# A four-layer graph network on one core: values and queries of the second attention split off a keys-only node stage, statistics operations in two others, and one-hot heads shared anew

**Profiler page.** The page is one execution under the profiler, slowest core; times in us unless marked ns, Lnnn a source line. Parts: engine busy times, 40 slices in busy tenths (PEclk is TensorE's granted clock), DMA queues, the critical chain, the costliest instruction groups (busy, mean ns, idle before and its releaser), DMA issues.

```text
span 6204.9 us, 76108 instructions
## 1 busy us (share of the span) xinstructions
PE 3094.2 (50%) x16560; PEld 2141.3 (35%) x16561; DVE 3128.8 (50%) x6069; ACT 910.2 (15%) x3309; POOL 4318.7 (70%) x4836
## 2 busy tenths in 40 slices
PE   3434355433335711444677748889767533323333
PEld 2333244433324611444333312234434333323333
DVE  8888322232224861333688888861466643352111
ACT  1121000000001000000255535540000032210000
POOL 1787777767777776777377739960577777736774
PEclk9965555555555555565899979999676565555566
DMA  1202111121122512333344421111344433321112
GB/s 55 64 20 66 42 48 48 48 30 26 26 21 53 117 20 48 80 81 80 68 128 127 125 53 57 57 34 34 108 129 128 105 94 98 98 46 47 51 51 42
DMA packets 240597, 411.76 MB, mean 66 GB/s; under 512 B 93253, under 2 KB 119346, under 8 KB 240434
## 3 DMA queue, kind: packets, MB, share of 16 engines
q0 software_dynamic: 132896, 235.87, 16.9%
q1 hardware_dynamic: 107642, 175.23, 9.7%
HBM read 363.52 MB, written 47.30 MB: 66 GB/s over the span
## 4 chain that ended last, share of the span: by engine, by line
POOL 50%; issue 29%; DVE 10%; PE 6%; DMA 2%; DVEq 2%; POOLq 1%; ACT 0%; SPq 0%; ACTq 0%; PEldq 0%
POOL work L657 38%; POOL rec_by_dst L618 6%; POOL rec_by_src L618 4%; DVE acc L1287 2%; PE ps L1973 1%; POOL idx_slot L652 1%; PE ps L1975 1%; PE ps L1766 1%; DVE work L784 1%; DVE work L1275 1%; DVE work L830 1%; DVEq L377 1%; PE ps L1758 0%; POOL node L694 0%; DVEq L1287 0%
## 5 line engine op out<-in xcount | busy, mean ns | idle before, releaser
L657 POOL DMA_INDIRECT work<-t_v,idx_slot x1248 | 1265.5, 1014 | 366.3 <-issue 332.2
L1701 PE MATMUL ps<-work 128*128 128x128 f32 (+1 forms) x2496 | 661.2, 448 | 713.1 <-DMA work<-t_v,idx_slot 365.7
L657 POOL DMA_INDIRECT work<-t_h,idx_slot x832 | 807.9, 971 | 240.1 <-issue 222.0
L1701 PEld LDWEIGHTS ps<-work 128*128 128x128 f32 x2496 | 588.8, 331 | 762.1 <-issue 738.2
L886 DVE TENSOR_TENSOR work<-rec_d,iota_f 128x1024 f32<-128x1024 f32 (+1 forms) x208 | 254.9, 1226 | 648.0 <-PE ps L1701 458.1
L886 DVE TENSOR_TENSOR work<-rec_s,iota_f 128x1024 bf16<-128x1024 f32 x104 | 127.5, 1226 | 800.2 <-PE ps L1701 799.6
L618 POOL DMA_INDIRECT rec_by_src<-sc_rec_s,sc_idx x400 | 427.9, 1070 | 115.6 <-issue 106.4
L657 POOL DMA_INDIRECT work<-t_xl,idx_slot x416 | 408.9, 983 | 120.1 <-issue 111.0
L618 POOL DMA_INDIRECT rec_by_dst<-sc_rec_d,sc_idx x400 | 408.3, 1021 | 115.6 <-issue 106.7
L657 POOL DMA_INDIRECT work<-t_k,idx_slot x416 | 402.2, 967 | 120.1 <-issue 111.0
L1920 PE MATMUL ps<-big,work 128*128 x832 | 394.0, 617 | 148.6 <-DVE work L1231 141.1
(11 more groups left out here) (381 smaller groups left out, 6092.6 us busy)
## 6 DMA issues: line engine op xcount, KB each, us to landing
work<-relT_by_dst SPq DMA_DIRECT2D x156, 256.0 KB
rows_of_h_by_position<-work SPq DMA_DIRECT2D x52, 512.0 KB
work<-rows_of_h_by_position SPq DMA_DIRECT2D x52, 512.0 KB
work<-t_v,idx_slot POOLq DMA_INDIRECT x1248
work<-relT_by_src SPq DMA_DIRECT2D x52, 256.0 KB
work<-dloT_by_src SPq DMA_DIRECT2D x52, 256.0 KB
work<-t_h,idx_slot POOLq DMA_INDIRECT x832
work<-loT_src SPq DMA_DIRECT2D x50, 256.0 KB
```

The source lines that it names most:

```text
L657: nc.gpsimd.indirect_dma_start(landing[:, h * HU + k, 0:width], None, table, bass.IndirectOffsetOnAxis(ap=idx_slot[:, h * HU + k:h * HU + ...
L1701: ins = M.matmul(psum_blocks[:, ds(b, 1), 0:width], oh[:, s, :], ring[:, h * HU + k, 0:width].unsqueeze(1), start=False, stop=False)
```

**Starting point.**

| what | number |
|---|---|
| median of three, us | 6216.45 |
| profiled execution, us | 6206.58 (span 6204.9) |
| busy, us (share): GpSimd | 4318.7 (70%) |
| VectorE | 3128.8 (50%) |
| TensorE matmul | 3094.2 (50%) |
| ScalarE | 910.2 (15%) |
| chain that ended last: gathers, L657 | 38% |
| n2: last sum added (L1178) to first gather | 2983.34 to 3043.23 |
| n3: last sum added (L1386) to first gather | 5504.33 to 5608.91 |
| VectorE, one operation on 128x640 in n3 | 0.82 |

**Reference program.**

```python
h = jnp.maximum(_layernorm(x), 0.0)          # ahead of each layer: stages n0, n1, n2, n3
def transformer_conv(x, src, dst, Wq, bq, Wk, bk, Wv, bv, Ws, bs, H, C, concat):
    q, k, v = (x @ W + b).reshape(n, H, C)   # for each of the three
    alpha = einsum('ehc,ehc->eh', q[dst], k[src]) / sqrt(C)
    p = exp(alpha - segment_max(alpha, dst)[dst])
    out = segment_sum(p[:, :, None] * v[src], dst) / segment_sum(p, dst)
    ...
    return out + x @ Ws + bs
h1 = relu(transformer_conv(h, ..., 4 heads of 128, concat))   # sweeps L2A (scores), L2C (values)
x = x + transformer_conv(h1, ..., 2 heads of 128, mean)       # stage n2b; sweeps L2D, L2F
h = relu(_layernorm(x)); hn = _layernorm(h) * gamma + beta    # stage n3
agg = segment_sum((hn * rsqrt(deg_out)[:, None])[src], dst)   # sweep L3
x = x + concat([hn, agg * rsqrt(deg_in)[:, None]]) @ W.T + b  # stage n4
```

**Change tried.**

1. L2C: of the 32 heads of a half, ScalarE makes 20, VectorE 6 and GpSimd 6 (ScalarE takes head 3 of tiles 1 and 3, and head 0 of tiles 6 and 7).
2. n2b computes only k for the table; h1 stays in acc. The gathers of L2D start when k is stored, q is computed after that, and v with the skip term is computed in L2D, two blocks per group of 32 tiles (ScalarE copies the block out of acc first).
3. n2 and n3 take mean and variance with bn_stats and bn_aggr for all 25 blocks, and ScalarE normalises block by block with scale and shift. The gathers of L2A and L3 wait for the table alone.
4. The skip term is added to x, and the roots of the degrees are taken, ahead of L2F.

```diff
+        BY_ACT = (1, 3)
+        OTHERS = [k for k in range(HU) if k not in BY_ACT]
...
-                sp.dma_start(table_rows(t_k2, i), kv[:, :, 0:256]).then_inc(ph("n2b_table"), 16)
-                sp.dma_start(table_rows(t_v2, i), kv[:, :, 256:512]).then_inc(ph("n2b_table"), 16)
-                sp.wait_ge(ph("n2b_table"), i * 32 + 32)
+                sp.dma_start(table_rows(t_k2, i), kv[:, :, 256 * (i % 2):256 * (i % 2) + 256]).then_inc(ph("node_rows"), 16)
...
+            def values_out(i, blocks):
+                sp.wait_ge(ph("node_filled"), FILLED["late"] + i + 1)
+                sp.sem_inc(s_gate, 1)
+                sp.dma_start(t_v2[ds(i * 2 * P, blocks * P), :].rearrange("(b p) f -> p b f", p=P),
+                             kv[:, 0:blocks, 256:512]).then_inc(ph("v2_table"), 16)
+                sp.wait_ge(ph("v2_table"), i * 16 + 16)
+                sp.sem_inc(ph("node_stored"), 1)
+
...
+            with sp.Fori(1, G) as i:
+                for h in range(S4):
+                    rel_row_l2d(i, h)
+                    if h == 1:
+                        values_out(i - 1, 2)
+            values_out(G - 1, NB - 2 * (G - 1))
...
             gate(ph("xl_table"), 32)
             gathers("L1C", 1, t_xl, 140, ring140)
-            gate(ph("n2_table"), 16 * CH)
-            gate(ph("stage_free"), FREE["n2"])
+            gate(ph("node_rows"), ROWS["n2"] + 16 * CH)
             gathers("L2A", 1, t_h2, F, ring)
...
-                    gate(ph("L2C_product"), m * HU + k + 1)
-                    nc.gpsimd.tensor_scalar(ohw[:, k % 4, 3 * P:4 * P], iota_f[:, :], relw[:, s, k, 0:1],
-                                            relw[:, s, k, 4:5], ALU.is_equal, ALU.mult).then_inc(ph("L2C_helped"), 1)
...
+                    if k == 4 and nxt:
+                        gate(ph("L2C_product"), m * HU + 4)
                         tile_weights(*nxt)
+                    if k in OTHERS:
+                        gate(ph("L2C_product"), m * HU + k + 1)
+                        nc.gpsimd.tensor_scalar(ohw[:, k % 4, 3 * P:4 * P], iota_f[:, :], relw[:, s, k, 0:1],
+                                                relw[:, s, k, 4:5], ALU.is_equal, ALU.mult).then_inc(ph("L2C_helped"), 1)
...
-            gate(ph("n2b_table"), 32 * CH)
+            gate(ph("node_rows"), ROWS["n2b"] + 16 * CH)
             gate(ph("stage_free"), FREE["n2b"])
             gathers("L2D", 1, t_k2, 256, ring256)
             gate(ph("scored"), SCORED["L2D"])
+            gate(ph("v2_table"), 16 * G)
             gathers("L2F", 1, t_v2, 256, ring256)
-            gate(ph("n3_table"), 16 * CH)
-            gate(ph("stage_free"), FREE["n3"])
+            gate(ph("node_rows"), ROWS["n3"] + 16 * CH)
             gathers("L3", 1, t_h3, F, ring)
...
+            def statistics(stage, wait=None):
+
+                for b in range(NB):
+                    if wait is not None:
+                        dve.wait_ge(ph("node_normed"), wait + b + 1)
+                    flow.did(V.bn_stats(bst[:, b, :], (x if wait is None else h_all)[:, b, :]))
+                dve.wait_ge(ph("flow"), flow.start + flow.n)
+                for b in range(NB):
+                    flow.did(V.bn_aggr(mean_var[:, b, :], bst[:, b, :]))
+                dve.wait_ge(ph("flow"), flow.start + flow.n)
+                link(V.tensor_scalar(dev, mean_var[:, :, 1], 1e-5, None, ALU.add))
+                dve.sem_inc(ph("node_stats"), 1)
...
+                link(V.reciprocal(inv, dev))
+                link(V.scalar_tensor_tensor(shift, mean_var[:, :, 0], -1.0, inv, ALU.mult, ALU.mult))
+                dve.sem_inc(ph("node_stats"), 1)
...
-                    if k % 2 == 0 and k < HU - 2:
+                    if k in (0, 2):
...
-                s = Steps(dve, ph("node_dve"), i, N2B, DONE["n2b"])
                 for b in range(CB):
-                    dve.wait_ge(ph("n2b_mm"), (i * CB + b) + 1)
-                    if b == 0:
-                        dve.wait_ge(ph("node_stored"), STORED["n2b"] + i + 1)
...
-                    s.did(V.scalar_tensor_tensor(q2[:, ds(i * CB + b, 1), :], pa[:, 0:256].unsqueeze(1), ROOTD, bl2[:, 0:256].unsqueeze(1),
-                                                 ALU.mult, ALU.add))
-                    s.did(V.tensor_tensor(kv[:, b, 0:256], pa[:, 256:512], bl2[:, 256:512], ALU.add))
-                    s.did(V.tensor_tensor(kv[:, b, 256:512], pb[:, 0:256], bl2[:, 512:768], ALU.add))
-                    V.tensor_tensor(s2[:, ds(i * CB + b, 1), :], pb[:, 256:384].unsqueeze(1), bl2[:, 768:896].unsqueeze(1),
+                    n = i * CB + b
+                    dve.wait_ge(ph("n2b_mm"), n + 1)
+                    if b == 0 and i >= 2:
+                        dve.wait_ge(ph("node_stored"), STORED["n2b"] + i)
+                    V.tensor_tensor(kv[:, b, 256 * (i % 2):256 * (i % 2) + 256], ps[:, 6 * (n % 2), 0:256], bl2[:, 256:512],
                                     ALU.add).then_inc(ph("n2b_evac"), 1)
                 dve.wait_ge(ph("n2b_evac"), i * CB + CB + 2)
                 dve.sem_inc(ph("node_filled"), 1)
-                s.end()
             dve.sem_inc(ph("stage_free"), 1)
+            for n in range(NB):
+                dve.wait_ge(ph("n2b_mm"), NB + n + 1)
+                V.scalar_tensor_tensor(q2[:, n, :], ps[:, 4 + n % 4, 0:256], ROOTD, bl2[:, 0:256], ALU.mult, ALU.add).then_inc(ph("n2b_evac"), 1)
+            dve.wait_ge(ph("n2b_evac"), 2 * NB + 2)
+            dve.sem_inc(ph("n2b_ready"), 1)
+
+            def late_values(i, n):
+                dve.wait_ge(ph("late_mm"), i * 2 + n + 1)
+                if n == 0:
+                    dve.wait_ge(ph("node_stored"), STORED["late"] + i)
+                V.tensor_tensor(kv[:, n, 256:512], ps[:, 4 + n, 0:256], bl2[:, 512:768], ALU.add)
+                V.tensor_tensor(s2[:, ds(i * 2 + n, 1), :], ps[:, 4 + n, 256:384].unsqueeze(1), bl2[:, 768:896].unsqueeze(1),
+                                ALU.add).then_inc(ph("late_evac"), 1)
+
+            def late_filled(i, blocks):
...
+            with dve.Fori(0, G - 1) as i:
+                for h in range(S4):
+                    scores_l2d(i, h, (i, h + 1) if h < S4 - 1 else (i + 1, 0))
+                    if h % 2:
+                        late_values(i, h // 2)
+                late_filled(i, 2)
...
+            link(V.tensor_tensor(x[:, :, :], x[:, :, :], s2, ALU.add))
+            dve.wait_ge(ph("deg_root"), 1)
+            link(V.reciprocal(sums[:, :, 2], sums[:, :, 1]))
+            link(V.reciprocal(sums[:, :, 3], sums[:, :, 0]))
             each_half(dve, mix)
             dve.wait_ge(ph("closed"), CLOSED["L2F"])
             link(V.tensor_tensor(x[:, :, :], x[:, :, :], psum_blocks, ALU.add))
...
+            statistics("n3")
+            statistics("n3b", NORMED["n3"])
+            for i in range(CH):
+                part = slice(i * CB, (i + 1) * CB)
+                dve.wait_ge(ph("node_normed"), NORMED["n3b"] + (i + 1) * CB)
+                link(V.tensor_tensor(hn_all[:, part, :], hn_all[:, part, :], rows3[:, 0:1, :].to_broadcast([P, CB, F]), ALU.mult))
+                link(V.tensor_tensor(hn_all[:, part, :], hn_all[:, part, :], rows3[:, 1:2, :].to_broadcast([P, CB, F]), ALU.add))
+                dve.sem_inc(ph("n3_rows"), 1)
...
+                link(V.tensor_tensor(msg_all[:, part, :], hn_all[:, part, :], bc(sums[:, part, 2], F), ALU.mult))
                 dve.sem_inc(ph("node_filled"), 1)
...
+            link(V.tensor_tensor(x[:, :, :], x[:, :, :], rows3[:, 2:3, :].to_broadcast([P, NB, F]), ALU.add))
...
+            def root(stage):
+                act.wait_ge(ph("node_stats"), VARS[stage] * 2 + 1)
+                A.activation(dev, dev, ACT.Sqrt).then_inc(ph("node_root"), 1)
+                act.wait_ge(ph("node_stats"), VARS[stage] * 2 + 2)
+
+            def norm(stage, i, to, what, x_):
+                for b in range(i * CB, (i + 1) * CB):
+                    A.activation(to[:, b, :], x_[:, b, :], what, bias=shift[:, b:b + 1], scale=inv[:, b:b + 1]).then_inc(ph("node_normed"), 1)
+
+            def keep_h2(i):
+                act.wait_ge(ph("node_normed"), NORMED["n2"] + (i + 1) * CB)
+                act.sem_inc(ph("node_filled"), 1)
                 act.wait_ge(ph("node_turned"), TURNED["n2"] + i + 2)
                 A.activation(h2T[:, i * CN:(i + 1) * CN], psf[:, 0:CN], ACT.Copy).then_inc(ph("node_hT"), 1)
+
+            root("n2")
+            norm("n2", 0, h_all, ACT.Relu, x)
+            for i in range(CH):
+                if i + 1 < CH:
+                    norm("n2", i + 1, h_all, ACT.Relu, x)
+                keep_h2(i)
...
-                    for hd in range(1, 3):
+                    for hd in (0,) * (k >= HU - 2) + (1, 2) + (3,) * (k in BY_ACT):
...
+            def late_in(i, n):
+                act.wait_ge(ph("late_evac"), i * 2 + n + 1)
+                A.activation(late_h[:, n, :].unsqueeze(1), acc[:, ds(i * 2 + n, 1), :], ACT.Copy).then_inc(ph("late_in"), 1)
...
+            root("n3")
```

(148 more changed lines are left out.)

115 lines of the change are left out of this document (45 added, 70 removed).

**Estimate beforehand.** The prediction took TensorE to bound n2b, GpSimd L2C and VectorE n3, with n2's gathers waiting for TensorE. Gains of 92 + 40 + 57 + 18 = 207 us gave about 6010 us, between 5965 and 6075.

**Outcome.** The kernel now needs 3.1% less time.

| | before | after |
|---|---|---|
| median, us | 6213.43 (6209.75 to 6219.58, 4 runs) | 6024.6 (6015.64 to 6025.6, 4 runs) |
| ratio | | 0.9692 (95%: 0.9675 to 0.9709) |
| profiled execution's span, us | 6204.9 | 6023.8 |
| busy: GpSimd, VectorE, TensorE, ScalarE, us | 4319, 3129, 3094, 910 | 4221, 3066, 3004, 997 |

The account below looks back on a forecast made before the run.

Parts of the forecast that it names:

- the split of the node stage n2b: Stage n2b, bound by TensorE: with k alone, L2D's gathers start about 107 us earlier; net gain 92 us.
- 15 us lost in the sweep: L2D: q needs 43 us before the first score, the ring holds some 41 us of gathers; 15 us counted lost.
- The late v blocks: L2D: v blocks add 65 to 130 us to TensorE's 375 of 546; the sweep stays at its gathers' pace.
- The risk named as the strongest: L2D: late v work makes TensorE the limit at 15 us a half, adding 240: 6250 us; slower given 0.02.
- n3: Node stage n3: VectorE is the whole 104 us up to the first gather; it comes to 47, gain 57 us.
- n2: Node stage n2: TensorE stays in the way of the scores, but gathers no longer wait for it; gain 18 us.
- The step that failed: L2C: GpSimd's eight heads are the limit; with six, TensorE sets the pace at 435 to 445 us, gain about 40.

**Why the prediction was right in total and wrong in one step.**

The kernel went from 6213.4 to 6024.6 us. It was forecast at 6010, with a range of 5965 to 6075. In order of time the parts spoken of are the node stage n2, the score sweep L2A, the value sweep L2C, the node stage n2b, the score sweep L2D, the value sweep L2F and the node stage n3. A half is eight tiles of 128 edges, and a sweep has 52 of them.

**The main cause is the split of the node stage n2b, as forecast.** It was forecast at 92 us net: the stage was to compute k alone, so that the first gather of L2D comes 107 us earlier, less 15 us lost in the sweep. The trace has the stage 108 us shorter up to that gather and the sweep 9 us longer, and with the stage put back whole the kernel took 6117.3 us, ratio 0.9843 against 0.9692, so the split is worth 94 us of 189 (99 by the trace). Two parts were told apart. With the gathers made to wait for q the kernel took 6047.2 us, and stage and sweep together were 32 us longer, so the early start is worth about 32 us and the v and skip work that left the stage, by difference, about 67.

**The late v blocks fitted into the sweep, as forecast.** TensorE was busy 393 of 550 us in the sweep, with them and with the rest of q. With q done before the gathers, the sweep with the v blocks took 533.3 us from first to last gather, against 531.2 before, so it keeps the pace of its gathers. The risk named as the strongest, 15 us a half with late blocks at the low clock, did not come. The granted clock was 0.87 in this sweep, against 0.62 before; what the blocks would cost at 0.62 no run shows.

**n3 and n2 came out close to their terms.** n3 was forecast at a gain of 57 us and gave 59.5 (104.6 to 45.1 us from the closing sum to the first gather), n2 at 18, without a sum, and gave 23.3 (59.9 to 36.6). No run took these two stages apart. In n3 the closeness is in part luck. The forecast of 47 us names two passes of statistics at 12 us, two of normalising at 8 and five chunks of scaling at 2.6. With 12 us for each pass they are 53 us before the last sum and the store, with 12 for both they are 41, and no overlap is named. The 45.1 us of the trace are 3.7 for the last sum, 7.9 for the first statistics, 9.7 for the first normalising, 3.3 up to the second one (its statistics ran beside the first normalising), 2.1 until the first chunk could be scaled, 13.9 for the scaling beside the rest of the normalising, and 4.5 for the store and the start of the gathers. The normalising was longer than the 8 us forecast, and overlap that the forecast does not name made up for it.

**The step that failed is L2C: a gain of 40 us was forecast because GpSimd was taken for its limit; it gave 18.** The prediction read eight weighted one-hots ("heads") of 1.03 us on GpSimd as the pace of a half, and let TensorE take over at 435 to 445 us. GpSimd was not the limit. With its two heads per half given back to it, L2C took 459.9 us, as without them (458.9). With the operation for two heads that had left VectorE put back instead, it took 477.6 us, as before the change (477.3), and the kernel 6035.8 us against 6024.6. So what held L2C was that one of VectorE's four head operations of a half. Whether its 0.42 us of load or its place in the order of VectorE's work counts was not told apart: with one more such operation taken off VectorE, L2C stayed at 460.7 us.

The two engines' loads were close, 438 us on GpSimd and 401 on VectorE of 478, and busy time alone pointed at the wrong one. VectorE also waits for its own previous addition to acc, 45 us in all; with it the two stand at 446 and 438, which is still no proof. The trace of the kernel before held a sign against GpSimd: TensorE (PE) and its weight loads (PEld) hardly waited for GpSimd's heads (L717), and far longer for VectorE's (L1275). Who waited for whom, us in total, times, longest:

```profile
PEld ps L1940 <- DVE work L1275: 220.0, 195, 10.8
PE ps L1940 <- DVE work L1275: 50.2, 51, 1.0
PEld ps L1940 <- POOL work L717: 26.8, 111, 0.5
PE ps L1940 <- POOL work L717: 1.6, 3, 0.6
```

Such a wait is put down to the engine that came last, so the rows do not show which engine holds the sweep: with eight heads on VectorE again, a sweep as long as before, they had 52 us for VectorE, 134 for ScalarE and 25 for GpSimd. For GpSimd they had 38 us at most in these kernels. What limits L2C at 459 to 461 us is not known.

The Trainium skill, page "Perfetto Trace Analysis", section "Optimizing Scalar/DVE Operations", says that moving some work to ScalarE may make sense when VectorE is saturated, and that a move between VectorE and GpSimd might not help. The traces agree with the first up to a point: the operation moved from VectorE to ScalarE gave 18 us, and a second one moved the same way gave nothing (460.7 us, with VectorE's waits up from 77 to 90 us). The caution did not apply here: of two kernels with 18 heads of a half on ScalarE, the one with eight on VectorE and six on GpSimd had L2C at 477.6 us and the one with six and eight at 459.9.

**A cost that the prediction left out is the skip term ahead of the next value sweep, L2F.** It was counted as a saving in n3 and not as a price ahead of the sweep. The stretch up to the end of L2F became 6.3 us longer. With the sum and the reciprocals put back behind the sweep the kernel took 6015.2 us (ratio 0.9685 against 0.9692), the same. At that place the ring of gathers is full and GpSimd waits for the first half of it to be used. It waited 6.4 us before, 11.2 after and 6.8 with the operations put back, so VectorE's operations there are on the path and cost 4.4 to 4.8 us of the 6.3. The rest has no known cause.

The gap of 18 us between forecast and result is L2C's 22, the 6 in the stretch of L2F and 3 in the score sweep L2A, less what n2b, n2 and n3 gave over their terms (7 + 5 + 2), and a rest of about 1 us. That the total missed by only 18 owes something to these terms cancelling.

**What to carry to other kernels.**

When a sweep over gathered rows is paced by its gathers, the node stage ahead of it should hold only what the gather's table needs; what is needed to use the rows can be computed while the ring fills (32 us here), and what a later sweep needs can go into the idle time of this one (67 us here for a sweep longer by 2 us). Before work is taken from the engine with the largest busy share, look whether the others wait for it: here GpSimd was busy 438 of 478 us, and TensorE with its weight loads waited only 28 us for it. Then put one share back at a time; that showed which engine held the loop, and that the next share gives nothing. Work moved ahead of a sweep is hidden only if the sweep's gathers aren't already waiting for a free buffer.

**What the runs showed of the hardware that was not expected.**

- bn_stats on 128x128 took 282 ns and bn_aggr on its six numbers 150 ns, and 25 of each in a row 4.93 and 1.76 us. ScalarE's normalising of a block took 478 ns, and 25 of them 9.72 us.
- The granted clock of a stretch with nearly the same work is not the same in each kernel: L2D without late blocks had 0.62 in the kernel before and 0.78 in the kernel with n2b whole again. TensorE was busy 371 and 300 us in the same 540 us of it, and from first to last gather the sweep took 531.2 and 530.9 us.
- GpSimd's one-hot took 1032 ns a piece before and 981 after, 1038 with eight heads of a half on VectorE again, 984 with eight on GpSimd again and 970 with four on VectorE. So it goes with VectorE's share of the heads and not with GpSimd's own. The cause was not looked for.
